# Four PSUM banks for row maxima and two for exponentials, in place of three and three

### What does this kernel compute?

```python
# x: (16, 512, 128); 16 heads of 8; 8 experts of 512, two of them per token
xn = layernorm(x)
latent = xn @ Wc_down
q = (latent @ Wq_up).reshape(B, T, 16, 8)
k, v = split(latent @ Wkv_up)             # one k and one v of 8, shared by all heads
att = softmax(causal(einsum('bthd,bsd->bhts', q, k) / sqrt(8)))
a = einsum('bhts,bsd->bthd', att, v).reshape(B, T, 128) @ Wc_proj
w = softmax(xn @ Wg + bg); top 2 of 8, renormalised
f = layernorm(sum over e of cw[:, e] * (gelu(xn @ W1[e] + b1[e]) @ W2[e] + b2[e])) * gamma + beta
out = x + a + f
```

### What does the change do?

The one ring constant becomes two, and every use of it takes the one of its own pass. The ring for maxima takes banks 0 to 3, that for exponentials banks 4 and 5; the other two banks stay. The scratch tile that VectorE's reduction writes gets a fourth buffer too.

```diff
-RING = 3
+RING_M = 4
+RING_E = 2
...
-def bank_freed(w):
+def bank_freed(w, ring):
...
-    before = [v - NU for v in range(NU) if v % RING == w % RING] + [v for v in range(w) if v % RING == w % RING]
+    before = [v - NU for v in range(NU) if v % ring == w % ring] + [v for v in range(w) if v % ring == w % ring]
     return before[-1] + 1
...
-        masked = sb("masked", [P, RING, T], BF16)
+        masked = sb("masked", [P, RING_M, T], BF16)
...
-        PS_MX, PS_EX, PS_PV, PS_MISC = 0, RING, 2 * RING, 2 * RING + 1
+        PS_MX, PS_EX, PS_PV, PS_MISC = 0, RING_M, RING_M + RING_E, RING_M + RING_E + 1
...
-                    if n_mx > 0 or w >= RING:
-                        pe.wait_ge(s["mx"], n_mx * NU + bank_freed(w))
-                    o = ps[:, PS_MX + w % RING, 0:gn * cols].rearrange("p (g c) -> p g c", g=gn)
+                    if n_mx > 0 or w >= RING_M:
+                        pe.wait_ge(s["mx"], n_mx * NU + bank_freed(w, RING_M))
+                    o = ps[:, PS_MX + w % RING_M, 0:gn * cols].rearrange("p (g c) -> p g c", g=gn)
...
-                    if n_ex > 0 or w >= RING:
-                        pe.wait_ge(s["ex"], n_ex * NU + bank_freed(w))
-                    o = ps[:, PS_EX + w % RING, 0:gn * cols].rearrange("p (g c) -> p g c", g=gn)
+                    if n_ex > 0 or w >= RING_E:
+                        pe.wait_ge(s["ex"], n_ex * NU + bank_freed(w, RING_E))
+                    o = ps[:, PS_EX + w % RING_E, 0:gn * cols].rearrange("p (g c) -> p g c", g=gn)
```

More of the change, by code:

```diff
@@ L675, in exp_unit @@
                     act.activation(pp_tile(i)[:, g0:g0 + gn, :],
-                                   ps[:, PS_EX + w % RING, 0:gn * cols].rearrange("p (g c) -> p g c", g=gn),
+                                   ps[:, PS_EX + w % RING_E, 0:gn * cols].rearrange("p (g c) -> p g c", g=gn),
                                    ACT.Exp, scale=SCALE).then_inc(s["ex"], 1)
@@ L928, in reduce @@
                             dve.wait_ge(s["nm"], n_mx)
-                        if w >= RING:
-                            dve.wait_ge(s["mx"], n_mx * NU + w - RING + 1)
+                        if w >= RING_M:
+                            dve.wait_ge(s["mx"], n_mx * NU + w - RING_M + 1)
                         for h in range(gn):
@@ L933, in reduce @@
                             r = dve.tensor_tensor_reduce(
-                                out=masked[:, w % RING, part], in0=later[:, T - cols:T],
-                                in1=ps[:, PS_MX + w % RING, part], scale=-1.0, scalar=3e38, op0=ALU.add, op1=ALU.min,
+                                out=masked[:, w % RING_M, part], in0=later[:, T - cols:T],
+                                in1=ps[:, PS_MX + w % RING_M, part], scale=-1.0, scalar=3e38, op0=ALU.add, op1=ALU.min,
                                 accum_out=nm[:, (g0 + h) * TT + i:(g0 + h) * TT + i + 1])
```

### What does the profiler show before the change?

The page is one execution under the profiler, slowest core; times in us unless marked ns, Lnnn a source line. Parts: engine busy times, 40 slices in busy tenths (PEclk is TensorE's granted clock), DMA queues, the critical chain, the costliest instruction groups (busy, mean ns, idle before and its releaser), DMA issues. The chain is left out here.

```text
span 1201.3 us, 21990 instructions
## 1 busy us (share of the span) xinstructions
PE 1074.4 (89%) x7147; PEld 705.5 (59%) x7147; DVE 703.3 (59%) x2962; ACT 647.7 (54%) x1274; POOL 517.4 (43%) x520
## 2 busy tenths in 40 slices
PE   4757789999999999999999999997989899989970
PEld 4734446566666667777777776564656555555540
DVE  7647787777777721111111127876887877877821
ACT  3314457767666743333333347665676677665750
POOL 8621045765765411111111104645554655544545
PEclk9997899999999999999999999998999999998985
DMA  8464011211211144444444414020110111110111
GB/s 241 169 254 172 19 31 60 75 51 54 75 53 51 62 181 150 149 150 150 150 149 150 152 69 132 20 62 26 56 44 22 60 34 49 55 29 24 33 40 35
DMA packets 68672, 106.22 MB, mean 88 GB/s; under 512 B 10880, under 2 KB 37952, under 8 KB 68560
## 3 DMA queue, kind: packets, MB, share of 16 engines
q1 hardware_dynamic: 52880, 54.73, 14.5%
q0 software_dynamic: 13808, 39.88, 9.8%
q10 hardware_dynamic: 1872, 10.22, 2.1%
HBM read 59.14 MB, written 41.42 MB: 84 GB/s over the span
## 5 line engine op out<-in xcount | busy, mean ns | idle before, releaser
L933 DVE CUSTOM_DVE_ANT_0 masked<-later,ps 128x128 bf16<-128x128 f32 (+3 forms) x1024 | 445.4, 483 | 142.8 <-PE ps L507 137.0
L675 ACT ACTIVATE pp<-ps 128x512 f32<-128x512 f32 (+1 forms) x704 | 371.8, 560 | 239.6 <-PE ps L537 236.1
L507 PE MATMUL ps<-kpad,qs 128*128 128x512 f32 (+1 forms) x704 | 316.3, 452 | 56.4 <-DVE nm L933 30.5
L523 PE MATMUL ps<-qs,kpad 128*128 128x512 f32 (+3 forms) x1024 | 279.0, 324 | 4.0 <-DMA qs<-ms 2.7
L507 PEld LDWEIGHTS ps<-kpad,qs 128*128 128x128 f32 x704 | 136.5, 194 | 196.7 <-issue 82.1
L661 ACT ACTIVATE hb<-ps,wt 128x512 f32<-128x512 f32 x156 | 106.7, 687 | 174.1 <-PE ps L459 169.6
L523 PEld LDWEIGHTS ps<-qs,kpad 128*128 128x128 f32 x1024 | 186.2, 192 | 21.0 <-ACT pp L675 4.4
L548 PE MATMUL ps<-pp,vv 128*32 128x512 f32 (+3 forms) x2048 | 193.1, 450 | 1.0 <-ACT pp L675 1.0
L1106 POOL TENSOR_TENSOR qs<-qr,qh 128x512 fp32r<-128x512 f32 x64 | 82.0, 1282 | 213.1 <-ACT qr L640 147.7
L537 PE MATMUL ps<-causal_t,ident_b 128*128 128x128 bf16 (+2 forms) x704 | 158.3, 255 | 0.0
L469 PE MATMUL ps<-wt,hb 128*128 128x128 f32 x1248 | 145.6, 275 | 0.0
(11 more groups left out here) (122 smaller groups left out, 1048.3 us busy)
## 6 DMA issues: line engine op xcount, KB each, us to landing
xs<-zt ACTq DMA_DIRECT2D x13, 768.0 KB, 9.3
xg<-xs SPq DMA_DIRECT2D x39, 256.0 KB, 2.8
xs<-yo SPq DMA_DIRECT2D x39, 256.0 KB, 2.0
xr<-in_L_attn_x_dram SPq DMA_DIRECT2D x32, 256.0 KB, 5.2
xhl<-xt SPq DMA_DIRECT2D x16, 512.0 KB, 2.9
xa<-xhl SPq DMA_DIRECT2D x16, 512.0 KB, 3.7
qs<-ms SPq DMA_DIRECT2D x512, 2.0 KB
out_dram<-xr SPq DMA_DIRECT2D x16, 256.0 KB, 2.3
```

Of the source, the lines that this page charges most:

```text
L507: pe.matmul(o, qs[:, n_mx % 4, bass.ts(i, P)], kpad[:, kb, g0:g0 + gn, 0:cols], start=True, stop=True, skip_group_check=True).then_inc(s[" ...
L523: pe.matmul(o[:, h, :], kpad[:, kb, g0 + h, bass.ts(i, P)], qs[:, n_ex % 4, i * P:T], start=(h == 0), stop=False, skip_group_check=True)
L675: act.activation(pp_tile(i)[:, g0:g0 + gn, :], ps[:, PS_EX + w % RING, 0:gn * cols].rearrange("p (g c) -> p g c", g=gn), ACT.Exp, scale=SC ...
L933: r = dve.tensor_tensor_reduce(out=masked[:, w % RING, part], in0=later[:, T - cols:T], in1=ps[:, PS_MX + w % RING, part], scale=-1.0, sca ...
```

### How long did it take before?

| what | value |
|---|---|
| median of three runs | 1210.89 us (1206.53 to 1210.96) |
| the profiled execution's own time | 1203.39 us |
| its span in the profile | 1201.3 us |
| TensorE matmul busy | 1074.4 us (89%) |
| VectorE busy | 703.3 us (59%) |
| ScalarE busy | 647.7 us (54%) |
| stretch 150 to 390 us (attention): TensorE, VectorE, ScalarE busy | 235.20, 179.16, 163.33 us of 240 |
| stretch 390 to 690 us (experts): the same | 299.13, 74.53, 122.53 us of 300 |
| stretch 760 to 1120 us (attention and combining): the same | 331.98, 276.74, 238.25 us of 360 |

### Did it help?

New time over old: 1.0093, so slower.

| what | before | after |
|---|---|---|
| median | 1208.71 us (1205.02 to 1210.96) | 1219.61 us (1218.33 to 1220.68) |
| ratio after to before | | 1.0093, 95% interval 1.006 to 1.0125 |
| span of the profiled execution | 1201.3 us | 1217.5 us |

The kernel became slower by about 11 us. The page after, the two score lines (one line lower than before), as matmul and as weight load: count | busy, mean ns | idle before it, and what ended most of that.

What follows compares the result with a forecast made beforehand. The prediction took TensorE's program order to bound the attention steps. It summed 29 + 2 - 22 = 9 us more, shaded to 5 us, and forecast 1216 us, range 1201 to 1232.

Steps and rivals of the forecast that it cites:

- TensorE's order bounds the attention steps: Attention steps: TensorE is busy 235 of 240 us before the experts and 332 of 360 us after; only waits stopping it count.
- Unit 9 loses 0.45 us in each of 64 steps, 29 us: Unit 9's scores for exponentials: must wait for unit 7's exponential, about 0.45 us per step, 29 us over 64 steps.
- No other unit stalls on the smaller ring: Other units, next step's unit 0 included: a product with v, projection or further unit lies between, so little stall expected.
- the 2 us set aside for ScalarE's late starts after combining: Scores for exponentials at units other than 9: 2 us added for late ScalarE starts after VectorE combines expert rows.
- The fourth bank for maxima saves 22 us: TensorE's waits for banks VectorE has yet to reduce: four banks cover the pauses for combining expert rows, saving 22 us.
- The sum of 9 us: Whole kernel: 29 + 2 - 22 = 9 us more, shaded to 5 us; slower by over 0.5% given 0.43.
- The larger reading: TensorE's waits for VectorE: weight loads' 79.3 us, not the matmuls' 30.5, measure the cost of VectorE's lateness.
- the other side: Whole kernel: some 45 us of weight-load waits come back, time 1197 us; faster by over 0.5% given 0.24.

### Why was the prediction right, and which term of its sum was off?

The change made the kernel slower, 1219.6 us against 1208.7 us, ratio 1.0093 (1.006 to 1.0125). **The main cause is one wait per step: with two banks for exponentials, TensorE, at the unit numbered 9 of the 11 that make up a step, waits for ScalarE's exponential of unit 7,** since the masks of units 7 and 8 are issued together and only one matmul lies between them and unit 9. In all 62 steps with both passes, unit 9 starts 0.05 us after that exponential ends. With the smaller ring alone the kernel took 1233.3 us, 27 us over the kernel before. With the change's rings and only unit 7's mask issued ahead of unit 8, the wait was gone and the kernel took 1198.75 us.

- *TensorE's order bounds the attention steps, and a wait counts only where it stops TensorE.* Right: the steps grew by what TensorE waited for, 0.5 us in those without other work.
- *Unit 9 loses 0.45 us in each of 64 steps, 29 us.* Right in place and nearly in size: 0.40 us at unit 9, and 0.10 us more at the start of unit 10. The weight load of unit 9 no longer ran ahead of its matmul while that waited (after the change both start at 908.42 us in one step; before it the load started at 908.27 and the matmul at 908.50); that this makes the 0.10 us fits but was not tried. In all it is 0.5 x 62 = 31 us by the traces and 27 us by the run with the smaller ring alone. The 0.49 us for unit 7's exponential came from dividing a merged row by three; the three last 0.49, 0.60 and 0.60 us and overlap, so it was luck that the division gave the first one's time.
- *No other unit stalls on the smaller ring.* Right: after the change every other unit started, in the median step, at least 0.39 us after the exponential it waits for had ended, and unit 0 of the next step 0.20 us at the least; units 2, 5 and 8 waited in one step each. Against the 2 us set aside for ScalarE's late starts after combining, the scores for exponentials of all units but unit 9 came 1.2 us later after their own maxima, summed over the whole run, with the smaller ring alone.
- *The fourth bank for maxima saves 22 us.* The place was right and the size was not: it was worth 13.7 us beside the smaller ring (1233.3 us without it, 1219.6 with it) and 12.0 us where the other ring stalls nobody (with unit 7's mask moved, three and three banks took 1210.8 us and four and two 1198.75). Of the 30.7 us that unit 3 had lost, unit 4 lost 8.5 us again, most of it in early steps in which VectorE also picks the tokens' experts (one had waited 5.6 us at unit 3 and waited 5.3 us at unit 4 instead), and units 5 and 8 lost 3.0 us each, mostly in steps that follow combining. There VectorE is behind by more than one bank covers.
- *What the sum leaves out: TensorE's granted clock.* Part of what the fourth bank gave back came with a higher clock and not from the wait alone. Beside the smaller ring, four steps had a longer stretch at the lower level, 1.2 GHz, with three banks than with four. The fourth bank made these 1.6 to 2.5 us shorter, 8.8 us in all, and other steps with such a wait mostly 0.4 to 0.9 us. Of the 14.4 us by which the steps of these two traces differ in all, an estimate from these figures puts 6 to 7 us down to the clock. With unit 7's mask moved, two such steps make 6.1 of the 11.8 us between three and three banks and four and two. No run held the clock fixed, so the split is not shown.
- *The sum of 9 us, shaded to 5 because the saving could be larger than matmul idle time shows.* The unshaded 9 was nearer to the measured 11. That nearness is partly luck: the cost was put at 31 us and measured 27.0, the saving at 22 and measured 13.7, and the two errors partly cancel. The larger reading was the weight loads' wait for VectorE, 79.3 us, and that row does not measure cost: it read 80.3 us after the change, though the matmuls' fell from 30.5 to 10.5 us and the fourth bank saved time. By their modelled ends, matmuls were still running in 69.0 of the 80.3 us. For the same reason the other side, 45 us saved and 1197 us, did not come.

### What carries over to other kernels?

What a ring of buffers costs is decided by its tightest pair in the producer's program order, not by its mean: list for each unit what the producer does between the release it gives the consumer and the reuse of that buffer, and set this against the consumer's duration. Here one pair was short by 0.4 us, and moving one mask ahead of the next unit's scores turned the same rings from 1.0093 into 0.9934 of the time before. Here the bank moved to the ring that waits was worth less than that ring's waits, since the consumer that was late was often still late at the next reuse.

### What did the runs show of the hardware that was not expected?

One wait cost more than its own length. The kernel before stood still for 1.81 us at unit 3 of the step around 901 us, and shortly after it the granted clock fell to its lower level, 1.2 GHz, for some 3.4 us. Windows of that stretch: from and to, length, busy time of PE, PEld, DVE, ACT and POOL with the count of instructions, then the granted clock (1.00 is 2.4 GHz), the DMA share and GB/s.

```profile
898.00:901.40 3.40, 1.66 (x15) 0.77 (x15) 3.18 (x21) 2.34 (x6) 0.61 (x2) 1.00 0.01 1
902.50:905.90 3.40, 3.40 (x17) 1.88 (x15) 2.73 (x12) 2.39 (x5) 1.13 (x1) 0.53 0.27 78
907.00:911.00 4.00, 4.00 (x33) 3.38 (x35) 3.70 (x12) 2.12 (x5) 2.83 (x3) 1.00 0.01 4
```

TensorE had been busy for 1.66 of the 3.40 us ahead of it. The kernel with three and two banks had the same fall in the same step, at 0.52, after a wait of 1.66 us there. With four banks the wait at unit 3 was gone and so was the fall, and that step came out 1.9 us shorter although it has the new wait at unit 9. It was not the only one. With three and two banks, a wait of 1.90 us at unit 3 three steps later was followed by another fall; with four and two that step, too, kept the higher level. The first two lines are of the kernel with three and two banks, the third is that step with four and two.

```profile
962.10:965.50 3.40, 1.50 (x14) 0.87 (x14) 3.33 (x23) 1.46 (x5) 1.27 (x2) 1.00 0.02 5
965.50:969.00 3.50, 3.50 (x17) 1.95 (x15) 2.92 (x14) 2.59 (x5) 1.13 (x1) 0.51 0.26 59
...
948.30:961.40 13.10, 12.13 (x82) 6.73 (x82) 11.03 (x54) 9.23 (x20) 6.78 (x7) 1.00 0.17 51
```

That step is 15.6 us long with three and two banks and 13.1 us with four and two.
